# Layer norm, masked linear and LoRA gate in split fp32: which of the first products run as whole fp32, with new orders of issue

### Which function is being tuned?

```python
x = L0_attn_data                                   # 2 x 1024 x 1024, fp32: 16 row tiles of 128
xn = layernorm(x)                                  # over the last axis, no scale or shift
w = weight * (block mask, 32 x 32 blocks)          # 1024 x 1024
s = einsum('bsk,nk->bsn', xn, w) + bias
# the gate, on the 2048 rows read as 2 samples:
q = mean of xn over the rows of a sample @ Wq.T
coeffs = softmax(q @ lora_keys.T / sqrt(128))      # 8 experts
ffn = xn @ W_org.T + sum_e coeffs[e] * (xn @ lora_down[e]) @ lora_up[e]
out = x + s * silu(ffn)
```

### What does the change do?

Before, the whole products are the two row tiles of group 0 with the two quadrants that make the left half of the output (B11, then B21). After, they are the four row tiles of groups 0 and 1 with B11 alone; the four products of the same tiles with B21 come later, as split ones. Two runs of identity transposes, of 16 and of 12, are put around the first step that spreads the mask counts (`CP0`); they write a bank that nobody reads. The five lists are new: the first weight and mask loads come earlier than the third row tile, and GpSimd's list has 69 steps instead of 40.

```diff
@@ products and operands
+IDLE = (16, 12, 6)
 def products():
     order = []
     for pairs in ((0, 1), range(2, WFIRST)):
-        for u in pairs:
-            order += [(u, (r, 0, k)) for k in range(2) for r in range(2)]
+        order += [(u, (r, 0, k)) for k in range(2) for u in pairs for r in range(2)]
         order += [(u, (r, 1, k)) for k in range(2) for u in pairs for r in range(2)]
 def whole(key):
     u, i = key
-    return u == 0 and i[1] == 0
+    return u < 2 and i[1:] == (0, 0)
@@ ORDER: DMA queue, TensorE, ScalarE, VectorE, GpSimd (the start of each; all five differ to the end)
-    LX0 LX2 LM0 LX1 LX3 LW0.0 LW0.1 LM1 LX4 LW1.1 LW1.0 LM2 LM3 LI LW2.0 LK LY LX5 RS2 LW3.0 ST2 RS0 LX6 LX8 RS1 RS4
+    LX0 LM0 LX1 LW0.0 LW0.1 LX2 LK LY LM1 LX3 LM2 LW1.1 LW1.0 LX4 LW2.0 LX5 RS0 LI LM3 ST4 LW3.0 ST7 RS2 LT6 LX6
...
-    TX0.0 TX0.1 CP0 P0 TX1.0 TX1.1 CP1 TX2.0 TX2.1 P1 P2 CP2 TX3.0 P3 TX3.1 K P4 CP3 TX4.0 P5 TX4.1 P6 P7 P8 P9 P10
+    TX0.0 TX0.1 Z0 CP0 Z1 P0 TX1.0 K TX1.1 TX2.0 P1 CP1 TX2.1 TX3.0 P2 P3 TX3.1 CP2 P4 P5 P6 TX4.0 P7 P8 CP3 P9
...
-    TC0.0 CA0.0 TC0.1 H4 H6 HB0.0.2 CA1.1 CA1.0 TC1.0 H2 H0 TC1.1 HB0.0.0 HB0.0.3 HB0.1.0 CA2.1 CA2.0 TC2.0 TC2.1
+    CA0.0 TC0.0 TC1.0 HB0.0.2 H4 TC0.1 CA1.0 CA1.1 TC2.0 TC1.1 HB0.0.3 H6 HB0.0.0 CA2.0 H1 TC3.0 H5 CA2.1 TC2.1
...
-    SN0 SN2 LN0.0 CA0.1 SN1 CB0 CM0 SN3 W0.1 W0.2 W0.3 LN1.1 LN2.0 LN2.1 V4 CB1 CM1 SN4 V2 V0 R1 W1.1 LN3.0 LN3.1
+    SN0 LN0.1 CA0.1 CB0 SN1 CM0 W0.0 W0.1 W0.2 W0.3 LN1.0 SN2 LN1.1 LN2.0 LN2.1 SN3 CB1 KD LN3.0 CM1 R1 V6 V4
...
-    SR0 LN0.1 SR2 SR1 W0.0 LN1.0 W1.0 SR4 SR3 W3.0 XR6 SR5 LN5.1 XR8 XR7 XR9 S3.1 XR11 XR10 S3.4 XR12 DT0.2 XR13
+    SR0 LN0.0 SR1 SR2 SR3 W1.1 LN3.1 W2.0 SR4 LN4.0 LN4.1 SR5 W3.0 XR6 T0.0.3 T0.0.1 XR7 T0.0.2 XR8 S3.1 S3.3
...
@@ waits that follow from it
         def wait_split(eng, t):
-            for kh in range(2):
-                eng.wait_ge(pe_P, index[(0, (t, 0, kh))] + 1)
-                wait_lo(eng, ("A", op_num[("a", 0, t, kh)]))
+            u, half = divmod(t, 2)
+            eng.wait_ge(pe_P, index[(u, (half, 0, 0))] + 1)
+            for kh in range(2):
+                wait_lo(eng, ("A", op_num[("a", u, half, kh)]))
...
@@ TensorE
+                elif kind == "Z":
+                    for _ in range(IDLE[st[1]]):
+                        nc.tensor.matmul(psA[:, ACC - 1, 0:P], ident[:, :], ident[:, :], start=True, stop=True,
+                                         is_transpose=True)
...
@@ ScalarE, TC: the tiles of groups 0 and 1 are now both copied to SBUF before they are split
-                    if t < 2:
+                    if t < 4:
                         act.wait_ge(pe_TX, tx_num[(t, kh)] + 1)
```

More of the change, by code:

```diff
@@ L125 @@
-    ST111 ST112 ST113 TS0 TS1
-    """,
-    """
-    TX0.0 TX0.1 CP0 P0 TX1.0 TX1.1 CP1 TX2.0 TX2.1 P1 P2 CP2 TX3.0 P3 TX3.1 K P4 CP3 TX4.0 P5 TX4.1 P6 P7 P8 P9 P10
-    P11 TX5.0 TX5.1 P12 BP6 P13 P14 P15 P16 BP7 BP8 P17 P18 BP9 P19 P20 P21 P22 P23 BP10 BP11 P24 P25 P26 P27 BP12
-    BP13 P28 P29 P30 P31 BP14 P32 P33 P34 P35 P36 P37 BP15 G0 P38 P39 P40 P41 P42 P43 P44 P45 P46 P47 P48 P49 P50
-    P51 P52 P53 P54 P55 P56 G1 P57 P58 E0.0.1 E0.1.1 E0.0.2 E0.1.2 E0.0.6 E0.1.6 E0.0.5 E0.1.5 E0.0.7 E0.1.7 E0.0.4
@@ L132 @@
[L132 to L136, removed]
@@ L159 @@
-    """,
-    """
-    SN0 SN2 LN0.0 CA0.1 SN1 CB0 CM0 SN3 W0.1 W0.2 W0.3 LN1.1 LN2.0 LN2.1 V4 CB1 CM1 SN4 V2 V0 R1 W1.1 LN3.0 LN3.1
[L162 to L169, removed]
-    VU0.2.0 VU0.3.1 VU0.5.0 UT0.4.1 QC56 VU0.2.1 VU0.6.0 EG0.0.0 EA0.0.0 VU0.6.1 EG0.1.0 GB1 VB1.0.0 QC58 VU0.5.1
@@ L171 @@
-    EG0.0.1 VU0.7.0 V55 VU0.7.1 VU0.4.0 VU0.4.1 EG0.1.1 EG0.0.3 EA0.1.0 EA0.0.3 GC1 EA0.0.2 EA0.1.3 EA0.1.2 VB1.0.1
-    VB1.1.0 EA0.0.1 VB1.2.1 EA0.1.1 VB1.2.0 T1.1.1 T1.0.3 T1.1.3 EG0.3.0 EG0.2.0 T1.0.2 T1.1.2 EA0.2.0 EA0.3.0
-    VB1.1.1 VB1.3.1 T1.1.4 EG0.2.1 VB1.0.3 VB1.0.2 VB1.4.0 EG0.3.1 EG0.2.3 VB1.3.0 EA0.2.3 EA0.2.2 VB1.4.1 EA0.3.3
-    VB1.2.2 VB1.2.3 EA0.2.1 VB1.1.2 EA0.3.1 EA0.3.2 T1.3.1 V50 VB1.1.3 T1.2.3 V49 T1.3.3 VB1.3.2 T1.2.2 VB1.3.3
-    T1.3.2 T1.2.4 T1.3.4 VB1.4.2 VB1.4.3 V51 VB1.5.3 V52 VB1.5.0 V54 VB1.5.1 VB1.5.2 S9.3 V53 VB1.6.0 VB1.6.1
@@ L176 @@
-    VB1.6.2 VB1.6.3 QC64 S9.1 QC60 S9.4 QM60 V58 QC65 V56 V59 QM64 V57 S10.1 V60 QR64 QR60 QM66 V62 S10.2 QR66 V61
-    S10.3 S10.4 QM65 QC67 QR65 QM67 QR67 V63 QC70 V64 S11.1 V67 V68 S11.2 QC73 V65 QM70 QM72 QR70 V70 QM73 S11.4
-    QR72 QC74 QM74 V66 V69 QR73 QC77 QR74 QM77 QR77 V71 V75 V74 S12.3 S12.1 QM79 S12.2 QR79 QC80 V76 S12.4 V72 QM80
-    V73 QR80 UT1.1.0 UT1.1.1 VU1.1.0 VU1.1.1 UT1.3.0 QC83 UT1.3.1 QM83 UT1.2.1 QC84 QR83 UT1.2.0 VU1.5.1 QM84
-    UT1.4.0 UT1.4.1 QR84 QM85 VU1.2.0 QC86 VU1.2.1 VU1.6.1 QR85 VU1.6.0 QM86 VU1.5.0 VU1.7.1 VU1.4.0 QR86 EG1.0.0
@@ L181 @@
-    VU1.7.0 EG1.1.0 EA1.0.0 EG1.0.1 VU1.4.1 VB2.0.0 VU1.3.0 EG1.1.1 EG1.0.3 VU1.3.1 EA1.0.3 EA1.1.0 EA1.0.2 EA1.1.3
-    VB2.2.0 VB2.1.0 EA1.0.1 VB2.2.1 EA1.1.2 EA1.1.1 T2.1.1 T2.0.3 EG1.2.0 VB2.1.1 T2.1.3 VB2.0.1 EG1.3.0 EA1.2.0
-    EA1.3.0 T2.0.2 T2.1.4 T2.0.4 EG1.2.1 VB2.4.1 VB2.3.0 VB2.0.3 EG1.3.1 VB2.4.0 VB2.3.1 EG1.2.3 VB2.0.2 EA1.2.3
-    EG1.3.3 EA1.2.2 EA1.3.3 V78 VB2.2.2 EA1.2.1 VB2.1.2 EA1.3.1 EA1.3.2 T2.2.1 VB2.2.3 T2.3.1 VB2.1.3 V77 T2.3.3
-    T2.2.2 VB2.3.2 VB2.3.3 T2.3.2 T2.2.4 T2.3.4 VB2.4.2 VB2.4.3 V79 V80 VB2.5.0 VB2.5.1 VB2.5.2 VB2.5.3 V81 VB2.6.3
@@ L186 @@
-    VB2.6.0 QC88 V82 S13.1 V83 VB2.6.1 VB2.6.2 S13.2 V85 QC92 V84 QM88 QR88 S14.1 S13.3 S13.4 V86 S14.2 V92 V89 QC93
-    QM92 V90 V87 QM93 V88 QR92 QR93 S14.3 QM94 V93 QC95 S14.4 V91 QC98 QR94 S15.3 QM95 S15.2 QR95 QM100 QR100 QC101
-    V97 QM101 V94 QR101 V99 QC102 QM98 V96 V98 QR98 V95 QM102 S15.4 QC105 QM105 V100 QR105 QC108 QM107 V102 V101
-    QM108 QR108 QR107 QC111 QC112 QM111 QR111 QM112 QR112 QM113 TQ0 QR113 TM0 TQ1 TR0 TM1 TR1
-    """,
-    """
-    SR0 LN0.1 SR2 SR1 W0.0 LN1.0 W1.0 SR4 SR3 W3.0 XR6 SR5 LN5.1 XR8 XR7 XR9 S3.1 XR11 XR10 S3.4 XR12 DT0.2 XR13
@@ L193 @@
-    XR14 S5.4 XR15 S7.2 EG0.1.3 T1.0.1 T1.0.4 EG0.3.3 T1.2.1 S9.2 S11.3 EG1.1.3 T2.0.1 T2.1.2 T2.2.3 S15.1 QR102
+    LX0 LM0 LX1 LW0.0 LW0.1 LX2 LK LY LM1 LX3 LM2 LW1.1 LW1.0 LX4 LW2.0 LX5 RS0 LI LM3 ST4 LW3.0 ST7 RS2 LT6 LX6
+    RS3 RS1 LX7 ST5 LX8 ST6 LX9 RS6 LT7 LX10 ST13 RS4 LX11 RS5 LX12 ST14 LT8 ST12 ST15 LX13 LT9 ST22 ST18 RS8
+    LX15 ST23 DL0 ST19 LX14 LT10 RS9 RS7 LT11 DS0.0 DS0.1 RS11 DL1 RS10 ST28 LT13 LT12 LT14 ST25 ST31 DS1.0 ST30
+    DS1.1 LT15 ST37 DL2 ST35 ST38 ST32 RS13 ST39 DS2.0 DS2.1 DL3 RS12 ST44 ST46 ST42 ST45 LG8.0 LG8.1 DS3.0
@@ new lines @@
+    LU0.1.1 LU0.1.0 LU0.7.0 DS3.1 ST51 ST52 LU0.7.1 LU0.3.0 LD0.0.0 LU0.3.1 LD0.1.0 LE0.0.0 LU0.2.0 LD0.0.3
+    LU0.2.1 LD0.0.1 LE0.1.0 ST49 LD0.0.2 LD0.1.3 LD0.1.1 LD0.1.2 LE0.0.1 LE0.0.3 LD0.2.0 LE0.1.1 ST58 LE0.1.3
+    LD0.3.0 LD0.3.1 LE0.1.2 ST57 LE0.0.2 LD0.2.2 LD0.2.1 LE0.2.0 ST56 LE0.3.0 LE0.2.1 LD0.2.3 LE0.3.1 LD0.3.3
+    ST55 RS14 LD0.3.2 LE0.3.3 LE0.2.3 LG10.0 LG9.0 LE0.2.2 LE0.3.2 RS15 LB2 LR0 LB3 LG9.1 LR1 LB1 LR2 LG10.1 LB0
+    LG11.0 LR3 LB4 LB6 LR6 ST60 LR4 ST65 LB7 ST66 ST64 LG11.1 LB5 LB8 LR7 LR5 LG12.0 ST67 LR8 LR10 ST70 ST72
@@ new lines @@
+    LB11 LB10 LR9 ST73 LB9 LB12 LR12 LG13.0 LR11 LG12.1 ST74 LU1.1.0 LU1.1.1 LB13 ST77 LU1.7.0 LU1.7.1 LR14 LR13
+    LU1.3.0 LD1.1.0 LB15 LD1.0.0 LU1.3.1 ST79 LU1.2.0 LB14 ST80 LU1.2.1 LR15 LD1.0.1 LD1.1.1 LE1.0.0 LE1.1.0
+    LD1.1.2 LD1.1.3 LD1.0.2 LE1.0.3 LE1.0.1 LE1.1.1 LD1.0.3 LE1.1.3 LD1.2.0 LE1.0.2 LE1.1.2 LD1.3.0 LE1.2.0
+    LD1.2.1 LE1.2.1 LD1.3.1 LE1.3.0 LB18 LE1.3.1 LD1.2.2 LD1.3.2 LE1.2.3 LG13.1 LE1.3.3 LD1.2.3 LE1.3.2 LE1.2.2
+    LD1.3.3 LB16 LB19 ST83 LR16 LR17 LB17 ST85 ST84 LG14.0 ST86 LG14.1 LR18 LB22 ST88 LB20 LR19 LG15.0 LB23
@@ new lines @@
+    LG15.1 LB21 ST92 LR21 ST93 LR20 LR22 LB24 ST95 ST94 ST98 LR26 LR25 ST100 LB25 LB26 LR23 LR24 ST101 LR27 LB28
+    LB27 LB29 ST102 LR28 ST105 ST107 LR30 LR29 LB30 LB31 ST108 LR31 ST111 ST112 ST113 TS0 TS1
+    """,
+    """
+    TX0.0 TX0.1 Z0 CP0 Z1 P0 TX1.0 K TX1.1 TX2.0 P1 CP1 TX2.1 TX3.0 P2 P3 TX3.1 CP2 P4 P5 P6 TX4.0 P7 P8 CP3 P9
+    TX5.0 TX4.1 P10 P11 P12 TX5.1 P13 BP6 P14 P15 P16 P17 BP7 P18 BP8 P19 P20 P21 P22 BP9 P23 P24 BP11 BP10 P25
+    P26 P27 P28 P29 BP12 P30 BP13 P31 P32 P33 P34 P35 P36 P37 P38 P39 BP14 G0 P40 P41 P42 P43 P44 BP15 P45 P46
@@ new lines @@
+    P47 P48 P49 P50 P51 P52 P53 P54 P55 P56 P57 P58 E0.0.1 E0.1.1 E0.0.2 E0.1.2 E0.0.6 E0.1.6 E0.0.5 E0.1.5
+    E0.0.7 G1 E0.1.7 E0.0.4 E0.1.4 E0.0.3 E0.1.3 E0.2.1 E0.3.1 E0.2.2 E0.3.2 E0.2.6 E0.3.6 E0.2.5 E0.3.5 E0.2.7
+    E0.3.7 E0.2.4 E0.3.4 E0.2.3 E0.3.3 P59 P60 P61 P62 P63 P64 P65 P66 P67 P68 P69 P70 P71 P72 P73 P74 P75 P76
+    P77 P78 P79 P80 P81 P82 P83 P84 P85 P86 E1.0.1 E1.1.1 E1.0.2 E1.1.2 E1.0.6 E1.1.6 E1.0.5 E1.1.5 E1.0.7
+    E1.1.7 E1.0.4 E1.1.4 E1.0.3 E1.1.3 E1.2.1 E1.3.1 E1.2.2 E1.3.2 E1.2.6 E1.3.6 E1.2.5 E1.3.5 E1.2.7 E1.3.7
@@ new lines @@
+    E1.2.4 E1.3.4 E1.2.3 E1.3.3 P87 P88 P89 P90 P91 P92 P93 P94 P95 P96 P97 P98 P99 P100 P101 P102 P103 P104
+    P105 P106 P107 P108 P109 P110 P111 P112 P113 P114
+    """,
+    """
```

(45 more changed lines are left out.)

34 lines of the change are left out of this document (21 added, 13 removed).

### What does the profiler show before the change?

How to read it: one execution, slowest core, us unless ns; L and a number is a source line. 1 busy time by engine, 2 the same in 40 slices (tenths; PEclk the granted TensorE clock), 3 DMA queues, 4 the chain that set the end, 5 groups by cost and what they waited for, 6 DMA issues and landing times.

```text
span 427.9 us, 6112 instructions
## 1 busy us (share of the span) xinstructions
PE 414.2 (97%) x1857; PEld 336.1 (79%) x1857; DVE 382.6 (89%) x592; ACT 240.8 (56%) x427; POOL 52.7 (12%) x61
## 2 busy tenths in 40 slices
...
GB/s 299 408 409 185 125 146 303 312 225 288 221 306 313 300 289 163 364 379 303 295 382 268 61 123 196 170 369 360 295 368 371 352 100 124 94 227 236 189 249 162
DMA packets 45280, 110.51 MB, mean 258 GB/s; under 512 B 4928, under 2 KB 6208, under 8 KB 44480
## 3 DMA queue, kind: packets, MB, share of 16 engines
...
HBM read 77.60 MB, written 32.51 MB: 257 GB/s over the span
## 4 chain that ended last, share of the span: by engine, by line
PE 36%; DMA 6%; DVE 6%; issue 4%; ACT 2%; SPq 1%; DVEq 0%; ACTq 0%
PE psA L1011 12%; PE psA L1012 12%; PE psA L1013 12%; DMA b_hi<-d_dram 2%; DMA d_snaps<-d_dram 1%; DMA b_raw<-in_up_dram 1%; DMA s_in<-s_dram 1%; DMA xres<-in_x_nat_dram 1%; DVE cst L1509 1%; DVE a_lo L1394 1%; DVE b_lo L1394 1%; DVE b_raw L1404 1%; SPq L974 0%; DVE cst L1477 0%; ACT cst L1295 0%
## 5 line engine op out<-in xcount | busy, mean ns | idle before, releaser
L1011 PE MATMUL psA<-b_hi,a_hi 128*128 128x512 f32 (+1 forms) x444 | 173.4, 391 | 0.6 <-ACT snaps L1279 0.6
L1013 PE MATMUL psA<-b_hi,a_lo 128*128 128x512 f32 (+1 forms) x444 | 172.1, 388 | 0.0
L1012 PE MATMUL psA<-b_lo,a_hi 128*128 128x512 f32 (+1 forms) x444 | 172.0, 387 | 0.0
L1011 PEld LDWEIGHTS psA<-b_hi,a_hi 128*128 128x128 f32 x444 | 83.4, 188 | 18.4 <-ACT snaps L1279 1.3
L1013 PEld LDWEIGHTS psA<-b_hi,a_lo 128*128 128x128 f32 x444 | 83.4, 188 | 17.3
L1012 PEld LDWEIGHTS psA<-b_lo,a_hi 128*128 128x128 f32 x444 | 83.4, 188 | 16.4
L1394 DVE TENSOR_TENSOR b_lo<-b_raw,b_hi 128x512 fp32r<-128x512 f32 (+2 forms) x78 | 59.6, 790 | 0.2 <-ACT b_hi L1235 0.2
L1235 ACT ACTIVATE b_hi<-b_raw 128x512 fp32r<-128x512 f32 (+2 forms) x66 | 44.7, 716 | 20.4 <-DVE b_raw L1401 5.1
L1279 ACT ACTIVATE snaps<-psA 128x512 f32<-128x512 f32 x39 | 23.1, 591 | 39.6 <-PE psA L1013 39.6
L1221 ACT ACTIVATE a_hi<-s_raw 128x512 fp32r<-128x512 f32 x52 | 31.7, 623 | 15.3 <-DVE s_raw L1385 13.6
L1394 DVE TENSOR_TENSOR a_lo<-s_raw,a_hi 128x512 fp32r<-128x512 f32 x52 | 35.1, 689 | 1.0 <-ACT a_hi L1221 0.8
...
## 6 DMA issues: line engine op xcount, KB each, us to landing
...
```

Source lines behind the costliest of these rows:

```text
L1011: nc.tensor.matmul(ps, l_hi, r_hi, start=first, stop=False, skip_group_check=True)
L1012: nc.tensor.matmul(ps, l_hi, r_lo, start=False, stop=False, skip_group_check=True)
L1013: return nc.tensor.matmul(ps, l_lo, r_hi, start=False, stop=over, skip_group_check=True)
```

### How fast was the old version?

| quantity | value |
|---|---|
| median of 3 runs | 430.11 us (429.53 to 430.23) |
| profiled execution, span of its instructions | 427.9 us |
| TensorE busy | 414.2 us, 97% of the span |
| VectorE busy | 382.6 us, 89% |
| ScalarE busy | 240.8 us, 56% |
| GpSimd busy | 52.7 us, 12% |
| mean granted TensorE clock | 0.991 of full speed |
| HBM traffic | 77.60 MB read, 32.51 MB written |

### What was predicted before the run?

The prediction took TensorE to set the end, once started busy almost without a gap. An earlier first split product saved 4.5 us, stalls cost 0.6: 430.1 - 4.5 + 0.6 = 426.2 us, range 423.6 to 430.0.

### What happened to the run time?

Run time went up by 8.9%.

The changed kernel takes 467.71 us (median of 6 runs, 465.86 to 469.77) against 430.30 us in the same sessions: a ratio of 1.0886, 95% interval 1.0860 to 1.0912. It is 37.4 us slower, where 4 us less was forecast. An execution more than 1.5% above the fastest of its kernel counts as slow and is left out of the medians; that is one of the four of the run with the old lists from 45 us on.

The account below looks back on a forecast made before the run.

Parts of the forecast that it names:

- The start: TensorE's first products: first whole one at 12.3 instead of 14.45 us, clock kept up, first split one at about 31.5 us.
- That these 4 us reach the end: From the first split product to the kernel's end: its 4.5 us earlier start comes off the total, less 0.6 us.
- is relieved since the first Strassen operands go to GpSimd: VectorE, full from 30 to 40 us: GpSimd makes these operands at 1618 ns per 512 columns, in time for later products.
- 0.6 us for stalls there: Allowance for stalls on VectorE and in the reshuffled later stages: 0.6 us added to the forecast time.
- The way named as the strongest to end slower: Stage changes and split phase: TensorE held 1 us or so each, lower clock after first product; 432 us; slower 0.13.

### Why was the prediction wrong?

The forecast was 426.2 us (423.6 to 430.0); the measured time is 467.7 us. The main cause: the new lists hand GpSimd 35 steps that VectorE had (and give 6 back), and GpSimd and VectorE hold each other up. While GpSimd reads SBUF, a VectorE instruction with two SBUF operands stands still until GpSimd's has ended, and the other way round. VectorE's instructions took 42.5 us longer than the same forms before (1.3 us in the kernel before), and TensorE, which VectorE feeds, waited: its idle time, span less busy time, went from 13.7 to 37.7 us. With GpSimd almost as busy and in the same places, but filling tiles with a constant instead of reading them, the kernel took 441.6 us in the one execution of it: some 26.1 us of the loss were the reads. 60 additions put on GpSimd in the kernel before, with nothing else changed, cost 9 us (439.8 us, one execution).

- **The start: right.** The first product was forecast for 12.3 us and came at 11.94; the clock stayed full from there to 40 us; the first split product was forecast for 31.5 us and came at 31.90, 4.1 us earlier than before.
- **That these 4 us reach the end: wrong.** At the split work that the kernel before starts at 53.5 us the lead was down to 0.2 us. A masking step of 4 us on GpSimd had held VectorE's normalising of a row tile for 3.3 us, and TensorE waited 2.5 us for it. With fills for GpSimd's reads the lead there was still 4.2 us; yet it too was lost, and the work that the kernel before starts at 116.3 us came 8.2 us late. No run carried it to the end.
- **That VectorE "is relieved since the first Strassen operands go to GpSimd": wrong, and the step that failed.** The exchange of steps took 29 instructions off VectorE and added 19 us to its busy time. The forecast took GpSimd's 1618 ns per 512 columns as the whole price. That mean was read from a list in which GpSimd's steps stood almost throughout beside reductions, statistics and operands from PSUM, so it did not show what the same step does beside a two-operand instruction: two subtractions of VectorE took 3.61 us beside a GpSimd multiply and 1.28 us beside GpSimd fills. The Trainium skill states the rule (SBUF — State Buffer, section Who interferes with whom): a VectorE instruction with two SBUF inputs contends with a GpSimd instruction that reads SBUF, not with one that only writes it, and the loser is held for the whole instruction. The traces agree with these two figures, and in one place the hold lasted beyond one instruction: a GpSimd sum took 10.76 us beside 16 VectorE steps.
- **"0.6 us for stalls there", on VectorE, "and in the reshuffled later stages": the term that was mis-sized.** It measured 37.4 + 4.1 = 41.5 us. Of these some 26.1 us are the reads. The other 15.4 us are lost without them. With the 35 steps back on VectorE and no reads of tiles left on GpSimd the kernel still took 446.2 us (one execution), and TensorE fell back by 17.8 us over the work that the kernel before does after 76.9 us. With the same new start and the old lists from 72 us on it fell back by 3.5 us there, which points to the new lists. That is argued and not shown, as this run came to that work 10.7 us late already, and a late TensorE meets fewer operands that are not ready.
- **The way named as the strongest to end slower** was that GpSimd's slower operands, or tighter buffers, hold TensorE for 1 us or so at the stage changes and in the split phase, and that the clock falls after the first product: 432 us in all. It had the right engine and the wrong mechanism. The clock did not fall there. TensorE's waits that the profile puts down to GpSimd came to 3.0 us (3.2 us before), and those put down to VectorE to 19.3 us (4.5 us before). Giving the 35 steps back alone brought 454.6 us, since even the GpSimd steps that the kernel before has too now stood beside two-operand instructions (VectorE's instructions were still 14.2 us too long).
- **The clock added to it.** The mean granted clock of the profiled executions fell from 0.991 to 0.973: 467.0 x 0.027 = 12.6 us of full clock not granted, against 427.9 x 0.009 = 3.9 us. Apart from one in the tail, the half-clock stretches begin in a wait of TensorE or up to 1.6 us behind one (at 52.4, 76.3, 120.7, 335.7, 376.7 and 390.3 us), so this is a part of what each wait costs, not a separate cause.

What stays open is how the 15.4 us split over the places of the new lists and the new order of products, and what the new start would be worth at the end with lists that fit it: the two runs that kept the new start and went back to the old lists at 45 and at 72 us lost 11 to 17 us where the lists were joined (443.4 and 441.8 us in all), and a joint without such a wait was not tried.
